# The first layer of a Fourier operator on raw channels: transforms ahead of the lift, the lift on the modes

## The chip, the cores and the metric

One Trainium2 chip, eight cores. Each core computes sixteen of the 128 images, with no exchange between cores. The metric is device time in microseconds of the slowest core; lower is better. Engines are named as the profile names them: PE (TensorE matmul), PEld (its weight loads), DVE (VectorE), ACT (ScalarE), POOL (GpSimd), SP (SyncE, which issues DMAs here); SPq, ACTq and POOLq are the engines' issuing of DMAs.

## The reference

What the change touches is the start of a Fourier neural operator with 32 channels (`width`) and 20 x 20 modes:

```python
x = coords @ fc0_w + fc0_b                    # coords (128, 64, 64, 3), the lift: 3 -> 32 channels
x = jnp.transpose(x, (0, 3, 1, 2))
for sw, cw, cb in four layers:
    x_ft = jnp.fft.rfft2(x, norm='ortho')     # in _spectral_conv
    out = jnp.einsum('bixy,ioxy->boxy', x_ft[:, :, :20, :20], sw)
    x1 = jnp.fft.irfft2(out_ft, s=(64, 64), norm='ortho')      # out placed in zeros
    x2 = jnp.einsum('bchw,oc->bohw', x, cw) + cb
    x = _gelu(x1 + x2)
```

Behind it come two dense layers (32 -> 64 -> 1), an attention-like block with a scan, a layer norm, a mixture of eight experts and a last layer norm (the tail). The lift is linear in the channels, as are the transforms: the modes of the lifted x are the lifted modes of the raw channels, with the bias at mode (0, 0) alone, and `x2` of the first layer is the raw x times `fc0_w cw`, with a bias of `fc0_b cw + cb`.

## The kernel before

A core holds x as 128 partitions (4 images' 32 channels) by 16,384 columns. Transforms are products with cosine and sine tables (`over_w`, `over_h`, `back_h`, `back_w`).

The lift of layer 0: x's raw channels are loaded four times over (`load_x`, L227 and L230), POOL and DVE split part of them into a rounded part and a rest (L721, L727, L1096, L1101), PE multiplies 16 blocks by `fc0_w` (`fc0`, L830), ACT and DVE evict with the bias (`x0`, L1002, L1089).

A layer then runs: half sums of x over W (`half_sums`, L279, on POOL; in layer 0 on DVE too), 32x32 block transposes on DVE (`turn`, L1078), 256 products over W (L853), evicted by ACT (L1018), 160 products over H (L873), evicted and transposed by DVE (L1130, L1136), 15 steps of mixing channels at each mode (L896), each against weights that POOL, and ACT for two steps, spread into blocks (`spread`, L294 and L290) from a stage that SP loads (`sw`). DVE evicts the mixed modes (L1145), DMAs from SP and ACT rearrange them (`load_v`, L313), PE transforms back over H (`back_over_h`, L910), evicted by DVE and ACT (L1154, L1038); then for each of 16 blocks PE runs the dense product (`channels`, L919) and the transform back over W (`finish`, L940) into one PSUM pair, and ACT evicts with Gelu (L1043) into x.

Each engine runs its own list in the order written, and waits on semaphores. PE waits for all four tables (`consts`) ahead of layer 0's products; SP loads x first, then the tables, then the weights of layer 0. From layer 1 on, POOL folds x as Gelu delivers it, while PE still finishes the layer before. The dense product of block n has four 64x64 products of 512 columns in the four quarters of the array.

Of the kernel before, what the change touches and what calls it, by code (L numbers as in the profile page):

```python
# [7 lines left out]
F32 = mybir.dt.float32  # L8
ALU = mybir.AluOpType
# [33 lines left out]
def dft_tables():  # L43
# [6 lines left out]
    over_h = np.zeros((2, HW, 4 * KR))  # L50
    h6 = over_h.reshape(2, HW, 2, 2, MODES, 2)
# [9 lines left out]
    for i in range(J):  # L61
        for odd in range(2):
            over_w[i, :, odd, 0, :, i // 2, i % 2], over_w[i, :, odd, 1, :, i // 2, i % 2] = cos[:32, odd::2], -sin[:32, odd::2]
    real = back_h.reshape(128, 128)
# [5 lines left out]
            "t_back_w": back_w.reshape(128, 128),  # L70
            "t_quads": np.repeat(np.eye(4), CH, axis=0)}


def build(nc, t, out):
    with ExitStack() as ctx:
# [7 lines left out]
        fc0_w = ctx.enter_context(nc.sbuf_tensor("fc0_parts", [128, 256], F32))[:, :]  # L83
        WORDS = 53208 - 256 - MODE_WORDS
# [7 lines left out]
        def take(n):  # L92
# [20 lines left out]
        xin = [Z[:, 4096 * o:4096 * o + 4096] for o in range(OCTS)]  # L113
# [16 lines left out]
        fc0_raw, fc_raw = modes[:, MODE_WORDS - 256:MODE_WORDS], S[:, 0:FC]  # L130
# [4 lines left out]
        x0_parts = [parts[:, i:i + 512] for i in (8192, 8704, 9216, 9728, 7168, 7680)]  # L135
# [7 lines left out]
        idle = W[0][:, 0:512]  # L143
        zero = take(1)


        X0_PARTS = (0, 1, 2, 3, 4, 5, 6, 7, 14, 15)
        X_PIECES = [(0, 1024 * i, 1024 * i + 1024) for i in range(4)] + [(1, 0, 2048), (1, 2048, 3072), (1, 3072, 4096)]
# [6 lines left out]

        xin_loaded = [sem(f"xin_loaded{i}") for i in range(len(X_PIECES))]
        fc0_loaded, fc0_cut, fc0_split, fc0_ps, x_dve = (sem(n) for n in ("fc0_loaded", "fc0_cut", "fc0_split", "fc0_ps", "x_dve"))
        xin_zeroed, idle_ready, xch_sb, xch_dve, xcl_sb, xcl_pool = (
            sem(n) for n in ("xin_zeroed", "idle_ready", "xch_sb", "xch_dve", "xcl_sb", "xcl_pool"))
# [3 lines left out]
        halves_sb, halves_dve, t_sb, y_ps, y_sb = (sem(n) for n in ("halves_sb", "halves_dve", "t_sb", "y_ps", "y_sb"))  # L163
# [32 lines left out]
        WARM_FIRST = 4  # L196
# [20 lines left out]
        def x_piece(c):  # L217
            o, c0 = divmod(512 * c, 4096)
            return [i for i, (a, b0, b1) in enumerate(X_PIECES) if a == o and b0 <= c0 < b1][0]

        def load_x(eng, pieces):

            for i in pieces:
                o, c0, c1 = X_PIECES[i]
                if o == 0 or c0 >= 512 * (X0_PARTS[8] - 8):
                    src = t["x"][o, :, c0:c1].rearrange("(o p) f -> o p f", o=1)
                    eng.dma_start(xin[o][:, c0:c1], src.to_broadcast([4, 32, c1 - c0])).then_inc(xin_loaded[i], 16)  # L227
                else:
                    eng.wait_ge(xin_zeroed, i - 3)
                    eng.dma_start(xin[1][0:32, c0:c1], t["x"][1, :, c0:c1]).then_inc(xin_loaded[i], 16)  # L230

# [1010 lines left out]
```

## Time and profile before

| | before |
|---|---|
| time of three runs | 659.83, 661.3, 663.93 us; median 661.3 |
| span of the profiled execution, slowest core (core 1) | 662.9 us; cores from 651.2 to 662.9 |
| PE busy | 559.9 us (84%) |
| DVE, ACT, POOL busy | 270.3, 265.7, 251.1 us |
| median of the dies' spans | 657.5 and 655.4 us |

The page gives the span of its execution and no time around it; the span lies 1.6 us above the median of the runs. Busy times are unions of an engine's instructions. A line number is that of the kernel file printed above; a line of a helper stands for all that call it. In rows with `[idle before <-releaser]` the bracket is the time that the engine stood still ahead of the first instruction, and what ended it.

### The profile page before, as it was taken

To read this page: it belongs to the slowest core of one execution; us is meant where nothing else is said; L and a number is where in the kernel's file an instruction comes from. 1 tells how busy PE (TensorE), PEld (TensorE's weight loads), DVE (VectorE), ACT (ScalarE), POOL (GpSimd) and SP (SyncE) were. 2 spreads that over 40 slices of the span, in tenths; PEclk is the share of its full clock that TensorE was granted. 3 is DMA by queue.
4 is the path that set the end of the run, shared out by engine and by line. 5 is a ranking of instruction groups with operands and counts; after the bars stand their busy time and mean duration, and the time that the engine had idled before them with its cause. 6 is when DMAs were issued, how large, how long until landed. Compare 5 with 4: busy or idle time off the path is not lost.

```text
span 662.9 us, 28505 instructions; the slowest of 8 cores (651.2 to 662.9 us)
## 1 busy us (share of the span) xinstructions
PE 559.9 (84%) x13517; PEld 422.4 (64%) x13517; DVE 270.3 (41%) x431; ACT 265.7 (40%) x402; POOL 251.1 (38%) x141
## 2 busy tenths in 40 slices
PE   5378596989889798999887999888889999987994
PEld 2137594867679587768876777888577742233563
DVE  4279854303284520237362023637211100068547
ACT  0366320253572124448211434731134467742542
POOL 2286824345580624657060665626000000035001
PEclk8597799899999979999898999989899999978987
DMA  3500002310000131000014100000510000000000
GB/s 90 148 21 2 18 31 64 100 44 4 5 7 3 47 116 45 4 4 8 3 27 137 44 4 4 9 3 23 161 62 5 4 3 0 1 0 1 0 1 16
DMA packets 7353, 21.04 MB, mean 32 GB/s; under 512 B 1028, under 2 KB 2436, under 8 KB 7076
## 3 DMA queue, kind: packets, MB, share of 16 engines
q1 hardware_dynamic: 6788, 18.39, 9.1%
q8 instruction: 106, 1.74, 1.1%
q10 hardware_dynamic: 384, 0.82, 0.5%
q0 software_dynamic: 64, 0.00, 0.1%
q14 instruction: 11, 0.09, 0.0%
HBM read 12.40 MB, written 0.26 MB: 19 GB/s over the span
## 4 chain that ended last, share of the span: by engine, by line
PE 63%; DVE 11%; POOL 8%; issue 6%; DMA 6%; ACT 2%; SPq 2%; ACTq 0%; DVEq 0%; POOLq 0%
PE ps L910 20%; PE ps L940 9%; PE ps L873 8%; PE ps L919 7%; POOL modes L279 6%; PE ps L982 5%; PE ps L853 4%; DMA arena<-x 3%; DMA modes<-modes 3%; PE ps L968 2%; PE ps L896 2%; DVE arena L1078 2%; DVE modes L279 2%; ACT arena L1043 2%; PE ps L371 1%
## 5 line engine op out<-in xcount | busy, mean ns | idle before, releaser
L279 POOL TENSOR_TENSOR modes<-arena 128x1024 f32<-128x1024 f32 x56 | 133.1, 2412 | 81.2 <-ACT arena L1043 43.9
L910 PE MATMUL ps<-arena,modes 128*32 128x128 f32 x4096 | 130.2, 284 | 14.7 <-DMA modes<-modes 13.0
L910 PEld LDWEIGHTS ps<-arena,modes 128*32 128x32 f32 x4096 | 114.5, 114 | 35.0 <-DMA modes<-modes 16.5
L1154 DVE COPY arena<-ps 128x512 f32<-128x512 f32 x64 | 44.3, 692 | 180.3 <-PE ps L910 110.4
L853 PE MATMUL ps<-arena 128*64 128x80 f32 x2048 | 82.0, 245 | 26.9 <-DVE arena L1078 26.5
L853 PEld LDWEIGHTS ps<-arena 128*64 128x64 f32 x2048 | 79.1, 148 | 31.1 <-DVE arena L1078 21.6
L940 PEld LDWEIGHTS ps<-arena 64*64 64x64 f32 x4096 | 76.5, 135 | 33.6 <-issue 32.5
L1043 ACT ACTIVATE arena<-ps,arena 128x1024 f32<-128x1024 f32 x64 | 70.4, 1115 | 62.3 <-PE ps L940 62.3
L1078 DVE STREAM_TRANSPOSE arena<-modes 128x1024 f32<-128x1024 f32 x64 | 75.1, 1219 | 49.7 <-ACT arena L1043 38.2
L1038 ACT ACTIVATE arena<-ps 128x512 f32<-128x512 f32 x64 | 38.3, 598 | 135.4 <-PE ps L910 135.4
L940 PE MATMUL ps<-arena 64*64 64x64 f32 x4096 | 78.0, 219 | 9.9 <-issue 9.7
L1018 ACT ACTIVATE modes<-ps 128x320 f32<-128x320 f32 x128 | 61.6, 483 | 44.2 <-PE ps L853 37.5
L919 PE MATMUL ps<-arena 64*64 64x512 f32 x512 | 72.3, 613 | 5.5 <-ACT arena L1043 4.0
L294 POOL TENSOR_TENSOR arena<-arena 128x1024 f32<-128x1024 f32 x20 | 40.1, 2040 | 54.4 <-DMA arena<-sw 54.4
L294 POOL TENSOR_TENSOR modes<-arena 128x1024 f32<-128x1024 f32 x16 | 29.8, 1892 | 67.4 <-PE ps L873 67.4
L873 PE MATMUL ps<-arena,modes 128*64 128x80 f32 x1280 | 54.0, 233 | 0.3 <-issue 0.3
L873 PEld LDWEIGHTS ps<-arena,modes 128*64 128x64 f32 x1280 | 53.5, 137 | 0.5 <-issue 0.5
L522 POOL TENSOR_TENSOR parts<-arena 128x512 fp32r<-128x512 f32 x2 | 2.5, 1263 | 119.3 <-DVE modes L1161 119.3
L1130 DVE COPY arena<-ps 128x320 f32<-128x320 f32 (+1 forms) x48 | 22.4, 480 | 43.1 <-PE ps L873 43.1
L1050 ACT ACTIVATE arena<-ps,arena 128x1024 f32<-128x1024 f32 x32 | 33.8, 1115 | 10.7 <-PE ps L982 10.7
L982 PE MATMUL ps<-arena,modes 64*128 64x512 f32 x128 | 31.5, 613 | 0.0
L919 PEld LDWEIGHTS ps<-arena 64*64 64x64 f32 x512 | 18.3, 136 | 17.8 <-issue 10.9
(139 smaller groups left out, 479.7 us busy)
## 6 DMA issues: line engine op xcount, KB each, us to landing
modes<-modes SPq DMA_DIRECT2D x56, 100.0 KB
arena<-sw SPq DMA_DIRECT2D x8, 640.0 KB, 4.7
arena<-x SPq DMA_DIRECT2D x5, 512.0 KB
arena<-tail_w SPq DMA_DIRECT2D x1, 1804.5 KB, 9.9
modes<-sw SPq DMA_DIRECT2D x4, 320.0 KB, 3.9
modes<-modes ACTq DMA_DIRECT2D x8, 100.0 KB
arena<-cwb SPq DMA_DIRECT2D x4, 64.5 KB, 1.9
arena<-x SPq DMA_DIRECT2D x1, 256.0 KB, 23.0
```

What stands on the lines that cost most here:

```text
L279: ops.tensor_tensor(halves[e % 6].rearrange("p (h w) -> p h w", w=32), src[:, 0], src[:, 1], ALU.subtract if odd else ALU.add).then_inc(do ...
L294: nc.gpsimd.tensor_tensor(dst, src.to_broadcast([128, 8, Q, CH]), own.to_broadcast([128, 8, Q, CH]), ALU.mult).then_inc(w_spread, 1)
L853: m = mm(o[p:p + 64, :, odd], T[u % 2][:, c0 + p // 64:c0 + 128:2], over_w[:, 80 * odd:80 * odd + 80], start=True, stop=True)
L873: m = mm(bank(F2_RING[n % 4])[p:p + 64, 2 * KR * c:2 * KR * c + 2 * KR], Y[:, c0:c0 + 64], over_h[:, 2 * KR * ri:2 * KR * ri + 2 * KR], st ...
L910: m = mm(bank(Z_RING[n % 2])[32 * part:32 * part + 32, 128 * c:128 * c + 128], V[qd][:, c0:c0 + 32], back_h[:, 128 * part:128 * part + 128 ...
L919: m = mm(bank8(OUT_PAIRS[n % 3] + i)[cols], cw[rows, rows], xcols(n, i)[rows], start=True, stop=False)
L940: m = mm(bank(OUT_PAIRS[n % 3] + i)[cols, 64 * h:64 * h + 64], Z[q, z0 + 64 * a:z0 + 64 * a + 64], back_w[q, q], start=False, stop=h == 7)
L982: ins = mm(bank(FC1_PAIRS[v % 3] + half), fc1_w[own(half)], fc_x(2 * v + half), start=True, stop=True)
L1018: nc.scalar.activation(dst[:, :, :, 2 * u:2 * u + 2], src, ACT.Identity).then_inc(y_sb, 1)
L1043: nc.scalar.activation(dst, src, ACT.Gelu, bias=cb).then_inc(x_ready, 2)
L1078: nc.vector.transpose(dst, src).then_inc(t_sb, 1)
L1154: nc.vector.tensor_copy(dst, src).then_inc(z_dve, 1)
```

## The change

Layer 0 no longer lifts x. Each core loads the three raw channels twice: once as rows with H on the partitions (`load_rows`, runs of one row of 64 values), for the transforms, and once as 12 rows (4 images x 3 channels) in four groups of partitions (`load_raw`), for the dense product. PE multiplies the rows by the table over H (`first_over_h`), then by the one over W (`first_over_w`), which gives the raw modes `Xraw`, 20 rows in each of four strips of 32 partitions. `lift` multiplies these by copies of `fc0_w` that DVE places with a mask (`lift_w`), in three parts, into the layout that the mixing reads; DVE adds the bias to mode (0, 0). The dense product takes the raw rows and `cw_raw`, which PE computes (`raw_channels`). The weights of the 15 mixing steps of layer 0 now lie in 15 tiles (`W0`), spread by POOL (8 steps), DVE (4) and ACT (3).

```diff
+        ON_DVE, ON_ACT = (3, 7, 11, 14), (4, 8, 12)
+        ON_POOL = [n for n in range(15) if n not in ON_DVE + ON_ACT]
+        def load_rows(eng, i):
+            for o in range(OCTS):
+                src = t["x"][o, 12 * i:12 * i + 12, :].rearrange("r (h w) -> h r w", w=HW)
+                dst = xh[64 * o:64 * o + 64, 768 * i:768 * i + 768].rearrange("p (r w) -> p r w", w=HW)
+                eng.dma_start(dst, src).then_inc(xh_loaded, 16)
+        def load_raw(eng):
+            for q in range(4):
+                for o in range(OCTS):
+                    for half in range(2):
...
+                        eng.dma_start(dst.rearrange("p (m f) -> p m f", f=512), src).then_inc(xr_loaded, 16)
...
         @block.sync
         def _(sp):
+            load_rows(sp, 0)
+            for i, (rows, n) in enumerate(((slice(0, 128), 128), (slice(128, 256), 128), (slice(256, 320), 64))):
+                sp.dma_start(stages0[i][0:n, :], t["sw"][0, rows]).then_inc(staged0[i], 16)
+            sp.dma_start(cwb, t["cwb"][0]).then_inc(layer_w, 16)
+            load_raw(sp)
+            for dst, name in ((back_h, "t_back_h"), (back_w, "t_back_w"), (over_w, "t_over_w"), (over_h, "t_over_h")):
+                sp.dma_start(dst, t[name]).then_inc(consts, 16)
...
         @block.tensor
+            def first_over_h():
+                pe.wait_ge(head_loaded, 48)
+                pe.wait_ge(xh_loaded, 64)
+                for k in range(2):
+                    for n in range(6):
+                        for i in range(2):
+                            c0 = 768 * i + 64 * (6 * k + n)
+                            m = mm(bank(A0_BANKS[k])[64 * i:64 * i + 64, 80 * n:80 * n + 80], xh[:, c0:c0 + 64], first_h,
+                                   start=True, stop=True)
+                    m.then_inc(a0_ps, 1)
+            def lift(tt):
+                if tt == 2:
+                    pe.wait_ge(lift_dve, 3)
+                    pe.wait_ge(lift_act, 4)
+                M = 128 if tt < 2 else 64
+                for k2 in range(2):
+                    for d in range(3):
+                        for q in range(4):
+                            rows, c0 = slice(32 * q, 32 * q + MODES), 768 * d + 128 * (2 * tt + k2)
...
+                            m = mm(o, lift_w[rows, c0:c0 + M], Xraw[rows, 160 * d:160 * d + 160], start=d == 0, stop=d == 2)
+                m.then_inc(lift_ps, 1)
+            first_over_h()
+            first_over_w()
+            raw_channels()
+            pe.wait_ge(b0_dve, 1)
+            pe.wait_ge(lift_ready, 3)
+            lift(0)
+            pe.wait_ge(raw_sb, 2)
+            lift(1)
+            lift(2)
             for l in range(LAYERS):
                 pe.wait_ge(consts, 16 * NCONST)
-                for u in range(4):
+                for u in range(4 if l else 0):
...
-                for n in range(12):
+                for n in range(12 if l else 0):
...
                 def channels(n):
                     for i in range(2):
+                        if l == 0:
+                            q = 32 * (i + 2 * (n % 2))
+                            m = mm(bank8(OUT_PAIRS[n % 3] + i), cw_raw[q:q + 12],
+                                   xr[q:q + 12, 512 * (n // 2):512 * (n // 2) + 512].rearrange("p (h w) -> p h w", h=8),
+                                   start=True, stop=False)
+                            continue
...
         @block.scalar
+            act.dma_start(first_h, t["t_first_h"]).then_inc(head_loaded, 16)
+            load_rows(act, 1)
...
+            act.dma_start(first_w, t["t_first_w"]).then_inc(head_loaded, 16)
...
+            act.wait_ge(a0_ps, 2)
+            nc.scalar.activation(*a0_step(1), ACT.Identity).then_inc(a0_act, 1)
...
         @block.vector
+            dve.wait_ge(head_loaded, 48)
+            for d in range(3):
...
+                nc.vector.tensor_tensor(lift_w[:, 768 * d:768 * d + 768].rearrange("p (s c) -> p s c", c=CH), mask, w0,
+                                        ALU.mult).then_inc(lift_ready, 1)
+            dve.wait_ge(a0_ps, 1)
+            nc.vector.tensor_copy(*a0_step(0)).then_inc(a0_dve, 1)
+            dve.wait_ge(b0_ps, 1)
+            nc.vector.tensor_copy(Xraw, bank(B0_BANK)[:, 0:480]).then_inc(b0_dve, 1)
+            for tt in range(3):
+                dve.wait_ge(lift_ps, tt + 1)
+                for q in (0, 2):
+                    nc.vector.tensor_copy(*lift_step(tt, q)).then_inc(lift_dve, 1)
...
+                dve.wait_ge(staged0[ON_DVE[tt] // 5], 16)
+                spread_first(nc.vector, ON_DVE[tt], w0_dve)
+            spread_first(nc.vector, ON_DVE[3], w0_dve)
```

On PE the start of the program was, before the change (L830 the lift, L853 over W, L873 over H, L896 the mixing, L919 the dense product, L910 back over H):

```order
L830 MATMUL ps<-arena,modes 128x512 x8
L853 MATMUL ps<-arena 64x2x40 x8
L830 MATMUL ps<-parts,fc_parts 128x512 x2
L853 MATMUL ps<-arena 64x2x40 x8
L830 MATMUL ps<-parts,fc_parts 128x512 x2
L853 MATMUL ps<-arena 64x2x40 x240
L873 MATMUL ps<-arena,modes 64x80 x160
L896 MATMUL ps<-arena 32x4x32 x40
L896 MATMUL ps<-modes,arena 32x4x32 x40
L896 MATMUL ps<-arena 32x2x32 x40
L919 MATMUL ps<-arena 64x512 x12
L910 MATMUL ps<-arena,modes 32x128 x288
```

And after the change (L848 over H, L860 over W, L866 to L871 the small products, L884 the lift, L968 the mixing, L991 the dense product, L982 back over H, L1018 back over W):

```order
L848 MATMUL ps<-arena 64x80 x24
L860 MATMUL ps<-arena 64x480 x4
L866 MATMUL ps<-arena 128x128
L870 MATMUL ps<-arena 128x128
L871 MATMUL ps<-arena 128x2
L884 MATMUL ps<-arena 128x20x8 x48
L884 MATMUL ps<-arena 64x20x8 x24
L968 MATMUL ps<-arena 32x4x32 x40
L968 MATMUL ps<-modes,arena 32x4x32 x40
L968 MATMUL ps<-arena 32x2x32 x40
L991 MATMUL ps<-arena 128x512 x6
L982 MATMUL ps<-arena,modes 32x128 x288
```

The 416 products over W and H of layer 0 and the lift's 32 have gone from ahead of the mixing, 103 others stand there, and the dense product of three blocks has 6 products in place of 12; the back transform follows as before.

On DVE, ahead of the copies of the mixed modes (L1215), the program after the change reads (L1160 the placing of `fc0_w`, L1164 and L1166 the evictions over H and W, L1170 those of the lift, L1176 the bias, L288 the spreads of weights):

```order
L1160 TENSOR_TENSOR arena<-arena 128x768 x3
L1164 COPY arena<-ps 128x2x120x2
L1166 COPY arena<-ps 128x480
L1170 COPY arena<-ps 128x80x4 x2
L1176 SCALAR_TENSOR_TENSOR arena<-arena 32x2x8
L288 TENSOR_TENSOR arena<-arena 128x1024
L1170 COPY arena<-ps 128x80x4 x2
L288 TENSOR_TENSOR modes<-arena 128x1024
L1170 COPY arena<-ps 64x80x4 x2
L288 TENSOR_TENSOR arena<-arena 64x8x64 x2
L1215 COPY modes<-ps 128x32x8 x10
L1215 COPY modes<-ps 128x32x4 x5
```

Before, folds, transposes and evictions over H stood there, and no spread of weights was on DVE; now the spreads stand between the evictions of the lift.

On SP's queue the DMAs ahead of `load_v` (L350) are, after the change:

```order
L296 DMA arena<-x 64x12x64 x2
L790 DMA arena<-sw 128x1280 x2
L790 DMA arena<-sw 64x1280
L791 DMA arena<-cwb 128x129
L306 DMA arena<-x 6x4x512 x16
L794 DMA arena<-t_back_h 128x512
L794 DMA arena<-t_back_w 128x128
L794 DMA arena<-t_over_w 128x160
L794 DMA arena<-t_over_h 128x160
```

The weights `sw` have moved from behind the tables to ahead of them, with the 16 raw pieces between.

## Rows read from the trace of the kernel before

**Rows 1.** The page: span.
```profile
span 662.9 us, 28505 instructions; the slowest of 8 cores (651.2 to 662.9 us)
```

**Rows 2.** Windows: us; busy of PE, PEld, DVE, ACT, POOL (instructions); PEclk, DMA share, GB/s.
```profile
0.00:114.74 114.74, 73.77 (x1148) 54.44 (x1148) 69.51 (x77) 37.14 (x67) 57.66 (x38) 0.81 0.19 53
114.74:233.24 118.50, 103.34 (x3249) 88.23 (x3249) 45.14 (x65) 46.34 (x71) 58.39 (x29) 0.98 0.11 32
...
470.68:662.90 192.22, 170.17 (x2625) 98.88 (x2625) 65.33 (x159) 92.24 (x124) 18.32 (x16) 0.94 0.06 19
```

**Rows 3.** The chain of waits, first stretch: start us, us, what.
```profile
13.31 21.94 DMA arena<-x
...
109.61 5.09 DMA modes<-modes
114.74 9.90 PE ps L910 x256
```

**Rows 4.** Timeline of the head: start us, us, engine line op, shapes, count.
```profile
15.34 1.28 ACT L1002 ACT_TABLE_LOAD   x1 [15.34 <-PE ps L830]
...
30.17 3.75 PE L830 MATMUL ps<-arena,modes 128*128 128x512 f32 x4 [8.06 <-DMA arena<-x]
...
38.83 7.03 PE L830 MATMUL ps<-arena,modes 128*128 128x512 f32 x16
38.84 1.53 DVE L279 TENSOR_TENSOR modes<-arena 128x1024 f32<-128x1024 f32 x1
```

**Rows 5.** Timeline, SP's queue: the issue of `load_v` in layer 0.
```profile
108.33 12.90 SPq L313 DMA_DIRECT2D modes<-modes  x14
```

**Rows 6.** Windows of single stretches, columns as in rows 2.
```profile
0.00:3.00 3.00, 1.54 (x2) 0.84 (x3) 1.70 (x2) 0.00 (x0) 1.55 (x7) 1.00 0.02 3
...
5.00:13.00 8.00, 2.94 (x5) 1.01 (x3) 1.66 (x2) 0.00 (x0) 2.08 (x2) 0.84 0.26 90
13.00:34.00 21.00, 8.28 (x13) 3.96 (x14) 6.64 (x10) 6.36 (x9) 4.11 (x4) 0.50 0.52 145
...
79.50:86.50 7.00, 5.76 (x160) 5.59 (x160) 1.14 (x2) 3.87 (x8) 0.58 (x1) 1.00 0.32 105
...
183.50:185.00 1.50, 1.50 (x50) 1.50 (x48) 1.50 (x2) 1.21 (x4) 0.73 (x1) 1.00 0.20 44
```

**Rows 7.** DMA issues: out<-in, queue, count, KB each, median us to landing.
```profile
arena<-sw SPq DMA_DIRECT2D x8, 640.0 KB, 4.7
...
arena<-cwb SPq DMA_DIRECT2D x4, 64.5 KB, 1.9
...
arena<-t_quads POOLq DMA_DIRECT2D x1, 2.0 KB, 6.8
```

**Rows 8.** DMA issues of the first 36 us alone, columns as in rows 7.
```profile
arena<-sw SPq DMA_DIRECT2D x1, 640.0 KB, 14.0
```

**Rows 9.** Timeline of PE where the two dense layers of the end alternate.
```profile
539.97 1.99 PE L982 MATMUL ps<-arena,modes 64*128 64x512 f32 x8
541.88 1.06 PE L968 MATMUL ps<-arena,modes 128*32 128x512 f32 x8
542.88 1.99 PE L982 MATMUL ps<-arena,modes 64*128 64x512 f32 x8
```

**Rows 10.** Groups by line and shape: busy us, mean ns, idle before.
```profile
L294 POOL TENSOR_TENSOR arena<-arena 128x1024 f32<-128x1024 f32 x20 | 40.1, 2040 | 54.4 <-DMA arena<-sw 54.4
...
L279 DVE TENSOR_TENSOR modes<-arena 128x1024 f32<-128x1024 f32 x8 | 20.0, 2504 | 0.2 <-PE ps L853 0.2
...
L294 POOL TENSOR_TENSOR arena<-modes,arena 128x512 f32<-128x512 f32 x16 | 16.1, 1037 | 0.5 <-DMA modes<-sw 0.5
...
L1145 DVE COPY modes<-ps 128x256 f32<-128x256 f32 x40 | 15.5, 421 | 0.3
L1130 DVE COPY arena<-ps 128x320 f32<-128x320 f32 x32 | 15.2, 485 | 38.9 <-PE ps L873 38.9
...
L1145 DVE COPY modes<-ps 128x128 f32<-128x128 f32 x20 | 5.6, 292 | 7.4 <-PE ps L896 7.4
```

More of the change, by code:

```diff
@@ L50, in dft_tables @@
     over_h = np.zeros((2, HW, 4 * KR))
+    first_w = np.zeros((2, HW, 2, 2, 32))
     h6 = over_h.reshape(2, HW, 2, 2, MODES, 2)
@@ L133, in build, with early @@
         fc1_w = fc_raw[:, 0:128]
-        x0_parts = [parts[:, i:i + 512] for i in (8192, 8704, 9216, 9728, 7168, 7680)]
         halves = [modes[:, MODE_WORDS - 2 * SF + 1024 * i:MODE_WORDS - 2 * SF + 1024 * i + 1024] for i in range(6)]
         quads = take(4)
-        idle = W[0][:, 0:512]
         zero = take(1)
-        X0_PARTS = (0, 1, 2, 3, 4, 5, 6, 7, 14, 15)
-        X_PIECES = [(0, 1024 * i, 1024 * i + 1024) for i in range(4)] + [(1, 0, 2048), (1, 2048, 3072), (1, 3072, 4096)]
+        cw_raw, cb_raw = take(128), take(2)
+        used = [0]
+        def early(n):
+            used[0] += n
+            assert used[0] <= 12288, used
+            return x[:, used[0] - n:used[0]]
+        xh, Xh, Xraw, first_h, first_w = early(1536), early(960), early(480), early(2 * KR), early(128)
+        picked, copies, lift_rows, lift_t, idle = early(24), early(128), early(128), early(128), early(512)
+        lift_all, lift_w = early(96), early(3 * 768)
+        stages0 = [stage, early(SW), early(SW)]
+        W0 = W + [T[0][:, 1024 * a:1024 * a + 1024] for a in range(4)] + [T[1][:, 0:1024]]
+        xr = x[:, 12288:16384]
         NCONST = 4
@@ L1107, in _ @@
+            spread_first(nc.vector, ON_DVE[3], w0_dve)
             for l in range(LAYERS):
-                for u in range(1, 4):
-                    if u == 1 and l:
-                        dve.wait_ge(x_ready, l * 32 + 24)
+                for u in range(1, 4 if l else 1):
+                    if u == 1:
+                        dve.wait_ge(x_ready, l * 32)
                     if u >= 2:
-                        dve.wait_ge(y_ps, l * 32 + 8 * (u - 1))
-                    if l == 0:
-                        fold_and_turn(u, 0)
-                        fold_and_turn(u, 1)
-                    else:
-                        for quarter in range(4):
-                            turn(l, u, quarter)
@@ L1121, in _ @@
-                for n in range(12):
+                        dve.wait_ge(y_ps, (l - 1) * 32 + 8 * (u - 1))
+                    for quarter in range(4):
+                        turn(l, u, quarter)
+                for n in range(12 if l else 0):
                     tt, k = divmod(n, 4)
```

374 lines of the change are left out of this document (184 added, 190 removed).

## The prediction

> **What bounds the kernel now.** The page's own execution spans 662.9 us on core 1; the three runs shown have a median of 661.3 us, 1.6 below it, and I take gains worked out in that trace off the median [rows 1]. I read the stretches first: cut at the four starts of the product over H on the way back (L910), the first layer costs 118.5 us from its start to the next (the two behind it 118.8 and 118.6), from the last start to the end it is 192.2, and what lies ahead of the first start is 114.7 us [rows 2]. In the 118.5 us TensorE is busy 103.3 at a granted clock of 0.98; in the first 114.7 it is busy 73.8 at 0.81. So the first stretch is the slack one.
>
> The chain of waits shows what that stretch consists of [rows 3]: the load of x (21.9 us of waiting in one entry), then folds, transposes, the products over W and H and the mixing one after the other, then 5.1 us of flight of the modes (`load_v`), and only then L910. `load_v` is issued at 108.33 [rows 5]: 6.4 us until the first L910 at 114.74.
>
> The change touches only what lies ahead of 114.7 us, and the dense product of layer 0 behind it. From the first L910 on, instructions, waits and DMAs stay as they were, so the question is: **when does layer 0 reach its first L910 in the new kernel?** I call that V. It was 114.7.
>
> **The change part by part.**
>
> *Removed ahead of V:* the lift (L830), its splitting on POOL and DVE, 28 ACT evictions, all folds and transposes of layer 0, 256 products over W and 160 over H. Nothing of it remains, so V is built up anew.
>
> *The raw rows land (H).* Four DMAs bring 3,072 runs of 256 bytes, two on SP's queue and two on ACT's; `first_h`, `first_w` and `lift_all` are on ACT's queue, the last two behind the rows, and PE waits for all. The trace has no run of 256 bytes. The nearest is cwb, 128 runs of 516 bytes: DMA share 0.20 x 16 engines x 1.5 us / 128 = 37.5 ns of an engine per run [rows 6]. 3,072 x 37.5 ns / 16 = 7.2 us. First bytes flowed at about 3 us [rows 6], and a cwb lands 1.9 us after its issue [rows 7]: 3.0 + 7.2 + 1.9, with a little for what stands behind on ACT's queue, gives **12.5**. Lower bound: by bytes (768 KB, where 640 KB of `sw` take 4.7 us with all latency [rows 7]) it would be 8.6, but `t_quads` on POOL's queue took 6.8 us to land, from an issue some 2 us into the span, and a third small table now follows it there: 9.5. Upper bound: every DMA as six cwb in a row, two deep on two queues: 3 + 2 x 6 x 1.9 = 26. I stay near the lower, since most of cwb's 1.9 us is not transfer.
>
> *Over H:* 24 products of the shape of L853, 48 instructions. Where the granted clock was 1.00, 160 of that kind kept PE busy for 5.76 us, 36 ns each [rows 6]. With PE waiting in the head the granted clock was 0.50 from 13 to 34 us [rows 6], which is the 1.2 GHz level; so 73 ns: **3.5**. ACT evicts the second half after a table load, which stands behind the wait: 1.28 [rows 4] + 0.6, a little above DVE's copies of 320 columns [rows 10], + handovers = **2.1**. DVE's three `lift_w` products and its half lie beside that.
>
> *Over W:* four products of 480 columns, two side by side. One of 512 took 1.7 us at the half clock (3.75 us for four instructions, two to a product, less the latency of the first) and 0.88 at the full one (7.03 for 16) [rows 4]: 2 x 1.7 x 480/512 = **3.2**; 6.4 if the halves do not overlap.
>
> *The small products for `cw_raw`,* with two ACT copies between, stand on PE ahead of the lift: three products of about 0.4 and ACT's 0.3 with handovers, **1.8**; nothing, at the least, if DVE's copy of `Xraw` covers it.
>
> *Lift on the modes:* 72 products of 160 columns, 20 rows each on four strips of rows. One alone would be 1.7 x 160/512 = 0.53 us at half clock, so 12.8 per 24 in series and 3.2 four abreast. No row shows four strips of rows. Two of 64 rows do run abreast: L982, four products in the 1.91 us to the start of the next group, where one alone is 0.88 [rows 4, 9]; four strips of columns do too, four products in 1.00 (L968). I take **4.0** for the first 24.
>
> *Then DVE sets the pace,* as it carries evictions and four spreads of weights in turn: two copies of 0.48 and the constant term, 1.3; the spread n = 3; two more copies of 1.0. The spread is a two-input operation beside POOL's: DVE's fold took 1.53 once and 2.5 in the mean, where POOL mostly ran the same [rows 4, 10]. I take 2.4 (1.5 alone). Sum **4.7**. The third part of the lift begins about there and ends 3.0 later, n = 7 (2.4) beside it: **2.6**. Its copies and two half spreads: 1.0 + 2.4 = **3.4**. Then 15 copies of the mixed modes, 10 x 0.42 + 5 x 0.29, **6.0** with the last handover [rows 10]. The flight of the modes: **6.4**.
>
> V = 12.5 + 3.5 + 2.1 + 3.2 + 1.8 + 4.0 + 4.7 + 2.6 + 3.4 + 6.0 + 6.4 = **50.2**, against 114.7: a gain of 64.5.
>
> *Costed at nothing:* POOL's eight spreads, 6 x 2.0 and 2 x 1.0 = 14 us [rows 10], from the landing of `sw` at about 15 to about 30; the mixing product that needs the last begins near 40. If `sw` lands over 10 us later, it costs what lies over. The constants now come last on SP's queue, behind 16 DMAs of raw pieces, and PE waits for them ahead of the mixing at about 36; 26 issues of 0.6 (SP's 14 of `load_v` took 12.9 us [rows 5], which includes blocking) end at 16 to 24, and I put the landing at 27.
>
> *Moved:* the dense product of layer 0 now has two products of 12 rows and 128 columns of output in place of four 64x64. By L982, a pair with the full width is 1.91 / 2 = 0.96; the old four, each in its quarter of the array, take one pass of 0.88 and a little. What is new is that two shapes alternate on PE sixteen times. Where two shapes alternate in the old kernel, L982 and L968 start 1.91 and 1.00 us apart [rows 9]; without any loss it would be 1.76 and 0.88 by the 0.88 of one product, so 0.1 is lost at a turn. I take 16 x 0.11 = **1.8**; 0 at the least, and 16 x 0.75 = 12 if two strips of 12 rows don't overlap.
> The Trainium skill, TensorEngine Tiling (Array Packing), Key Properties, says that a switch of tiling mode drains the engine. That speaks against this part; by the rule the 1.8 is needed, without it this term is 0 and the sum 596.8.
>
> Gain 64.5 - 1.8 = 62.7; 661.3 - 62.7 = **598.6 us**.
>
> **The rivals.**
>
> *A, the raw rows land late.* H = 26, the upper bound, everything else the same: 598.6 + 13.5 = 612.1. For it: 3,072 short runs are of a kind that the trace doesn't have, and the `sw` of the old head took 14.0 us to land where later ones took 4.7 [rows 7, 8]. Against: it stood behind x pieces that used only 0.26 of the engines [rows 6]. 0.15.
> The Trainium skill, DMA: Bandwidth & Descriptors, Specifications, gives 512 bytes as the least size for line rate; smaller ones become read-modify-write. By it a run costs more than its bytes, which points to this rival; no run of that size is in this trace.
>
> *B, the queue starves the mixing.* `sw` or the constants, with the raw pieces ahead, land at 46 in place of 36 at the latest: + 10, 608.6. For it: 14 issues of `load_v` held SP for 12.9 us [rows 5], and here 26 stand in a row. Against: 2.9 MB in all is 21 us even at the 136 GB/s of a 640 KB piece with its latency, which would end at 24. 0.10.
>
> *C, narrow strips don't overlap.* Lift in series: 12.8 in place of 4.0, two more parts at full clock + 4 each that no longer hide, + 3.2 over W, + 10 in layer 0's dense products: 598.6 + 8.8 + 8 + 3.2 + 10.2 = 628.8. L982 and L910 speak against it. 0.05.
>
> *D, all goes well.* H = 9.5 (-3), the clock at full in the head (half of 3.5, 3.2 and 4.0: -5.4), spreads not slowed by POOL (-2.7), no loss at the switches (-1.8): 585.7. The clock was low there before, so the whole of it is unlikely. 0.15.
>
> *E, slower than before.* The rows are not shared among engines but run one after the other: 3,072 x 37.5 ns = 115 us, H = 120, V = 158, 706 us. It decides once H passes 12.5 + 62.7 = 75, that is at 23 ns per run in series. The x pieces, with 4 as their slowest dimension, used about four of the 16 engines (share 0.26); the rows have 64 there, so a spread is to be expected. 0.02.
>
> **How the numbers follow.** Forecast 0.53 with 592 to 606; A 0.15, B 0.10, C 0.05, D 0.15, E 0.02. The range takes in A and B and all but the end of D: **586 to 613**. One per cent, 6.6 us, is about what a measurement of this kernel can tell from no change; every case but E is far beyond it: faster 0.97, same 0.01, slower 0.02.
>
> **What would show it.** Right: the first L910 (now L982) near 50 us, the layers behind it still 118 to 119 us; the product over H (L848) starting at 12 to 13; DVE without gaps from the first lift copy to the last mixed mode. Wrong: L848 waiting for x or ACT's small tables past 20 us (A); PE waiting at the mixing for POOL, for `sw` or the constants (B); lift instructions end to end and more than 1.2 us per dense pair (C); a layer 0 stretch behind V over 122 us, which would put a cost on the switches that I didn't see.

## The result and the profile after

The changed kernel takes **620.7 us** (median of four runs, 617.2 to 627.0) against 661.7 us for the kernel before on the same chip: ratio 0.9344, 95% interval 0.9299 to 0.9388. It is faster by 41 us; the forecast was 63 us, 598.6, with 586 to 613 as its range. So the direction was right and the time lies 7.7 us above the range. The ratio, here and in the table below, is taken from the fast runs of each kernel alone (in the run of 627.0 us two cores had a lower granted clock), so it differs a little from the quotient of the medians.

The page of the profiled execution (slowest core: core 5), its span and the chain of waits by line:

```profile
span 619.7 us, 26910 instructions; the slowest of 8 cores (601.5 to 619.7 us)
...
PE ps L982 21%; PE ps L1018 10%; PE ps L933 6%; PE ps L997 6%; POOL modes L272 5%; PE ps L1063 5%; DMA arena<-t_first_w 3%; DMA modes<-modes 3%; PE ps L915 3%; PE ps L991 3%; PE ps L1049 3%; PE ps L968 2%; ACT arena L1130 2%; PE ps L884 2%; DVE modes L1215 1%
```

A small table, `t_first_w`, holds 3% of the whole chain, 21.2 us. The same windows as in [rows 2], cut at each layer's first product over H on the way back (now L982), with the columns given there:

```profile
0.00:60.97 60.97, 33.51 (x467) 24.37 (x467) 19.51 (x33) 8.84 (x21) 17.35 (x16) 0.69 0.33 75
60.97:187.30 126.33, 113.55 (x3200) 92.55 (x3200) 45.13 (x65) 46.30 (x71) 58.34 (x29) 0.89 0.11 30
187.30:306.71 119.41, 104.85 (x3248) 89.55 (x3248) 45.20 (x65) 44.86 (x70) 58.39 (x29) 0.96 0.11 31
306.71:426.09 119.38, 103.39 (x3248) 89.23 (x3248) 45.12 (x65) 45.08 (x70) 58.38 (x29) 0.97 0.11 32
426.09:619.70 193.61, 170.97 (x2625) 101.69 (x2625) 65.28 (x159) 91.89 (x124) 18.30 (x16) 0.93 0.06 19
```

The first line is V: 61.0 us where 50.2 was forecast. The second is layer 0 behind it: 126.3 where 118.5 + 1.8 = 120.3 was forecast. PE is busy 10.2 us more there than in [rows 2] with 49 instructions fewer, and the granted clock is 0.89 in place of 0.98. In the forecast's terms the span should have been 662.9 - 62.7 = 600.2. The 19.5 us above it are 10.8 in V, 6.0 in layer 0, 1.4 in the two layers behind it and 1.4 at the end. The last two are within the spread between cores (115 to 120 and 191 to 195 us). The rest of the 22.1 us is that span and median stand differently here (+1.0) from before (-1.6).

**First miss: V.** PE's timeline up to the first L982 (start us, us, engine line op, shapes, count, idle before and its releaser):

```profile
24.61 3.47 PE L848 MATMUL ps<-arena 128*64 128x80 f32 x48 [17.39 <-DMA arena<-t_first_w]
31.50 3.47 PE L860 MATMUL ps<-arena 64*64 64x480 f32 x8 [3.42 <-DVE arena L1164]
34.90 0.79 PE L866 MATMUL ps<-arena 12*128 12x128 f32 x2
...
37.00 6.78 PE L884 MATMUL ps<-arena 20*128 20x160 f32 x96
...
60.97 5.25 PE L982 MATMUL ps<-arena,modes 128*32 128x128 f32 x132 [3.84 <-DMA modes<-modes]
```

DVE's timeline of the same stretch, from its first wait to the copies of the mixed modes:

```profile
24.66 6.21 DVE L1160 TENSOR_TENSOR arena<-arena 128x768 f32<-128x768 f32 x3 [23.11 <-DMA arena<-t_first_w]
30.80 0.64 DVE L1164 COPY arena<-ps 128x480 f32<-128x480 f32 x1
...
41.66 1.21 DVE L288 TENSOR_TENSOR arena<-arena 128x1024 f32<-128x1024 f32 x1
43.85 0.89 DVE L1170 COPY arena<-ps 128x320 f32<-128x320 f32 x2 [0.98 <-PE ps L884]
...
48.29 0.88 DVE L1170 COPY arena<-ps 64x320 f32<-64x320 f32 x2 [2.42 <-PE ps L884]
...
50.30 5.28 DVE L1215 COPY modes<-ps 128x256 f32<-128x256 f32 x15
```

And the DMA issues of the first 40 us (queue, count, KB each, median us to landing), which answer to [rows 7, 8]:

```profile
arena<-sw SPq DMA_DIRECT2D x2, 640.0 KB, 16.0
...
arena<-x ACTq DMA_DIRECT2D x2, 192.0 KB, 12.4
...
arena<-t_first_w ACTq DMA_DIRECT2D x1, 64.0 KB, 21.2
```

Both PE and DVE stand still until `t_first_w`, 64 KB, has landed, 21.2 us after its issue at 3.3. It is only the last to come: the rows are late too. The 12.4 us are the middle of two landings, and the slower of these two DMAs took 19.4 us, so that the last rows were there at 21.4 us (14.1 to 21.4 on the eight cores). From 24.6 on the head runs nearly as forecast.

**Second miss: layer 0.** PE where the dense products (L991) and the products back over W (L1018) of layer 0 alternate:

```profile
81.12 1.28 PE L1018 MATMUL ps<-arena 64*64 64x64 f32 x73 [0.76 <-issue]
84.04 2.03 PE L991 MATMUL ps<-arena 12*128 12x512 f32 x4 [1.64 <-ACT arena L1130]
86.00 1.99 PE L1018 MATMUL ps<-arena 64*64 64x64 f32 x64
87.92 2.08 PE L991 MATMUL ps<-arena 12*128 12x512 f32 x4
```

The same place in the kernel before, with L919 and L940:

```profile
138.34 1.09 PE L919 MATMUL ps<-arena 64*64 64x512 f32 x8 [1.61 <-ACT arena L1043]
...
140.18 1.04 PE L919 MATMUL ps<-arena 64*64 64x512 f32 x8
141.04 1.24 PE L940 MATMUL ps<-arena 64*64 64x64 f32 x64
142.02 1.12 PE L919 MATMUL ps<-arena 64*64 64x512 f32 x8
```

A block (from one dense product to the next) took 1.84 us and now takes 3.88. The granted clock of this stretch, core 5:

```profile
84.10:104.60 20.50, 20.50 (x384) 12.51 (x388) 0.00 (x0) 6.16 (x6) 4.65 (x2) 0.50 0.04 15
```

PE has no gap at all for 20.5 us, and the clock stays at 0.50, the 1.2 GHz level. Seven of the eight cores show such a stretch of 17 to 27 us; on core 6, where the clock stayed at 1.00 there, layer 0 took 118.2 us. PE pauses ahead of these groups in both kernels, until ACT's first Gelu is done (1.61 and 1.64 us), but before the change the clock stayed up.

The 16 blocks come in two halves of layer 0, eight each. The stretch at half clock is in the first half. In the second, the same products ran at a granted clock of 1.00 on all eight cores (on core 5 from 120.5 to 134.7 us), with a block in 2.15 us:

```profile
122.93 1.13 PE L991 MATMUL ps<-arena 12*128 12x512 f32 x4 [0.36 <-ACT arena L1130]
...
125.08 1.13 PE L991 MATMUL ps<-arena 12*128 12x512 f32 x4
```

So whatever these products do to the clock, they don't do it each time.

### The profile page after: what moved, and what is told of

Its sections match the earlier page's. It is cut to its first block, busy times and chain, and to the rows that moved or that the text cites. A ratio compares the mean times of both kernels' runs of the same rounds, so it can differ in the third digit from the quotient of the medians.

```text
span 619.7 us, 26910 instructions; the slowest of 8 cores (601.5 to 619.7 us)
## 1 busy us (share of the span) xinstructions
PE 526.3 (85%) x12783; PEld 397.4 (64%) x12783; DVE 220.2 (36%) x387; ACT 237.0 (38%) x356; POOL 210.7 (34%) x119
## 3 DMA queue, kind: packets, MB, share of 16 engines
q8 instruction: 100, 1.64, 1.1%
## 4 chain that ended last, share of the span: by engine, by line
PE 67%; DVE 10%; issue 7%; DMA 7%; POOL 5%; ACT 2%; ACTq 1%; SPq 0%; DVEq 0%; POOLq 0%
PE ps L982 21%; PE ps L1018 10%; PE ps L933 6%; PE ps L997 6%; POOL modes L272 5%; PE ps L1063 5%; DMA arena<-t_first_w 3%; DMA modes<-modes 3%; PE ps L915 3%; PE ps L991 3%; PE ps L1049 3%; PE ps L968 2%; ACT arena L1130 2%; PE ps L884 2%; DVE modes L1215 1%
## 5 line engine op out<-in xcount | busy, mean ns | idle before, releaser
L982 PE MATMUL ps<-arena,modes 128*32 128x128 f32 x4096 | 129.1, 284 | 18.1 <-DMA modes<-modes 14.5
L272 POOL TENSOR_TENSOR modes<-arena 128x1024 f32<-128x1024 f32 x48 | 112.9, 2384 | 83.8 <-ACT arena L1130 54.6
L982 PEld LDWEIGHTS ps<-arena,modes 128*32 128x32 f32 x4096 | 114.2, 114 | 37.6 <-DMA modes<-modes 18.0
L1018 PEld LDWEIGHTS ps<-arena 64*64 64x64 f32 x4096 | 78.9, 144 | 41.2 <-issue 41.1
L1018 PE MATMUL ps<-arena 64*64 64x64 f32 x4096 | 81.0, 229 | 11.2 <-issue 11.1
L1152 DVE STREAM_TRANSPOSE arena<-modes 128x1024 f32<-128x1024 f32 x48 | 56.2, 1219 | 45.8 <-ACT arena L1130 37.8
L915 PE MATMUL ps<-arena 128*64 128x80 f32 x1536 | 60.3, 243 | 12.5 <-DVE arena L1152 10.5
L915 PEld LDWEIGHTS ps<-arena 128*64 128x64 f32 x1536 | 58.5, 146 | 14.1 <-DVE arena L1152 11.5
L1107 ACT ACTIVATE modes<-ps 128x320 f32<-128x320 f32 x96 | 46.1, 482 | 24.4 <-PE ps L915 19.0
L997 PE MATMUL ps<-arena 64*64 64x512 f32 x384 | 52.2, 607 | 2.1 <-ACT arena L1130 2.1
L933 PE MATMUL ps<-arena,modes 128*64 128x80 f32 x960 | 40.3, 233 | 0.0
L331 POOL TENSOR_TENSOR modes<-arena 128x1024 f32<-128x1024 f32 x12 | 22.3, 1893 | 52.6 <-PE ps L933 52.6
L933 PEld LDWEIGHTS ps<-arena,modes 128*64 128x64 f32 x960 | 40.0, 137 | 0.0
L1137 ACT ACTIVATE arena<-ps,arena 128x1024 f32<-128x1024 f32 x32 | 33.8, 1113 | 10.7 <-PE ps L1063 10.7
L408 PE MATMUL ps<-arena 128*128 128x512 f32 x50 | 24.4, 626 | 0.0
## 6 DMA issues: line engine op xcount, KB each, us to landing
arena<-x ACTq DMA_DIRECT2D x2, 192.0 KB, 12.4
```

The costliest lines, as they stand in the source:

```text
L272: ops.tensor_tensor(halves[e % 6].rearrange("p (h w) -> p h w", w=32), src[:, 0], src[:, 1], ALU.subtract if odd else ALU.add).then_inc(do ...
L331: nc.gpsimd.tensor_tensor(dst, src.to_broadcast([128, 8, Q, CH]), own.to_broadcast([128, 8, Q, CH]), ALU.mult).then_inc(w_spread, 1)
L915: m = mm(o[p:p + 64, :, odd], T[u % 2][:, c0 + p // 64:c0 + 128:2], over_w[:, 80 * odd:80 * odd + 80], start=True, stop=True)
L933: m = mm(bank(F2_RING[n % 4])[p:p + 64, 2 * KR * c:2 * KR * c + 2 * KR], Y[:, c0:c0 + 64], over_h[:, 2 * KR * ri:2 * KR * ri + 2 * KR], st ...
L982: m = mm(bank(Z_RING[n % 2])[32 * part:32 * part + 32, 128 * c:128 * c + 128], V[qd][:, c0:c0 + 32], back_h[:, 128 * part:128 * part + 128 ...
L997: m = mm(bank8(OUT_PAIRS[n % 3] + i)[cols], cw[rows, rows], xcols(n, i)[rows], start=True, stop=False)
```

## The experiments

Two questions stay open in the trace. What held the last rows and `t_first_w`: the 16 raw pieces (their slowest dimension is 6), the weights `sw`, or the short runs themselves? And what keeps the clock low in layer 0: the pause ahead of it, or the products that now stand there? This table has all runs; they were measured on several chips, and the ratio is to the kernel before on the same chip. L848, V and layer 0's stretch are medians over the eight cores of one profiled execution; "half clock" counts the cores with over 10 us of granted clock 0.50 in layer 0's finish.

| kernel | us | ratio to before, 95% | L848 | V | layer 0 | half clock |
|---|---|---|---|---|---|---|
| changed | 620.7 | 0.934 (0.930 to 0.939) | 22.5 | 59.6 | 126.3 | 7 |
| raw pieces last | 621.1 | 0.935 (0.931 to 0.940) | 19.4 | 55.3 | 129.9 | 8 |
| `sw` late | 614.1 | 0.925 (0.920 to 0.929) | 13.0 | 48.9 | 129.7 | 8 |
| head's loads first | 607.3 | 0.916 (0.911 to 0.921) | 10.4 | 44.2 | 127.9 | 8 |
| Gelu's table early | 620.3 | 0.935 (0.928 to 0.942) | 21.4 | 56.0 | 127.4 | 7 |
| four 64x64 | 612.8 | 0.923 (0.918 to 0.928) | 21.5 | 58.9 | 118.3 | 0 |
| 32 rows | 618.4 | 0.935 (0.927 to 0.942) | 21.6 | 56.8 | 126.7 | 8 |
| 64 rows by 128 | 611.8 | 0.925 (0.918 to 0.932) | 20.7 | 55.7 | 119.5 | 0 |
| loads first, four 64x64 | 600.1 | 0.903 (0.899 to 0.907) | 10.3 | 43.2 | 117.4 | 0 |
| the same, table early | 596.6 | 0.899 (0.895 to 0.903) | 10.4 | 42.6 | 116.8 | 0 |

### Raw pieces last

```diff
             sp.dma_start(cwb, t["cwb"][0]).then_inc(layer_w, 16)
-            load_raw(sp)
...
                 sp.dma_start(dst, t[name]).then_inc(consts, 16)
+            sp.wait_ge(head_loaded, 48)
+            load_raw(sp)
```

> SP's order: the raw pieces go behind the constants and wait until the head's tables have landed. In the changed kernel t_first_w lands 21.2 us after its issue, in a stretch in which the 16 DMA engines are busy only 0.35 to 0.5 of the time, and PE waits for it until 24.6 us. Theory S (the raw pieces, whose slowest dimension is 6, sit on six engines and t_first_w's runs on those engines have to share with them): the first product over H (L848) starts at 15 to 16 us, V falls by 8 to 9, the time by 8 to 9 us (ratio about 0.987). Rival R (the short runs of the raw rows and of the small tables are slow by themselves, whatever else is on the queues): L848 stays at 24 to 25 and the time is the same.

Measured: no change in time. `t_first_w` still needed 14.7 us on core 5 and L848 started at 19.4 in the median, 3 us earlier; V fell by 4.3. Part of both is scatter: the runs further down that leave the rows, the tables and `sw` as they are have L848 at 20.7 to 21.6 and V at 55.7 to 58.9. PE's first product of the head on core 5, and the landing:

```profile
18.01 3.47 PE L849 MATMUL ps<-arena 128*64 128x80 f32 x48 [10.34 <-DMA arena<-t_first_w]
```

```profile
arena<-t_first_w ACTq DMA_DIRECT2D x1, 64.0 KB, 14.7
```

Theory S missed: the raw pieces are the small part. What V gained did not reach the time, since layer 0 became longer by 3.5: three cores had a second stretch of half clock, at 120 to 142 us.

### `sw` late, raw pieces early

```diff
-                sp.dma_start(stages0[i][0:n, :], t["sw"][0, rows]).then_inc(staged0[i], 16)
             sp.dma_start(cwb, t["cwb"][0]).then_inc(layer_w, 16)
             load_raw(sp)
+            sp.wait_ge(head_loaded, 48)
+            sp.wait_ge(xh_loaded, 64)
...
+                sp.dma_start(stages0[i][0:n, :], t["sw"][0, rows]).then_inc(staged0[i], 16)
```

> SP's order: rows, cwb, the 16 raw pieces at once, then a wait for the head's tables and raw rows, then sw and the constants. So the raw pieces are in flight beside the rows and first_w, and sw is not. With the raw pieces held back, t_first_w still took 14.7 to 16.1 us to land; with sw held back too, 6.2 to 7.5. Theory W (sw, whose long runs share the engines with the rows' short ones, is the larger part of the delay): L848 at 13 to 16 us, time some 6 to 10 below the changed kernel's 620. Rival P (either of them fills the queue alike; both must be gone): L848 at 18 to 22, time within 3 of 620.

Measured: L848 at 13.0, V 10.7 us lower, the time 6.6 lower. DMA issues, core 5:

```profile
arena<-x ACTq DMA_DIRECT2D x2, 192.0 KB, 6.9
...
arena<-t_first_w ACTq DMA_DIRECT2D x1, 64.0 KB, 9.7
```

Theory W holds: with `sw` out of the way the rows on ACT's queue land in 6.9 in place of 12.4 us in the median of two and `t_first_w` in 9.7 in place of 21.2, with all raw pieces still beside them. The Trainium skill, DMA: Bandwidth & Descriptors, Queues, rings and completion order, says that a DMA engine goes round the queues that have work and takes a whole packet from one before it goes to the next; by that rule short runs on ACT's queue wait behind `sw`'s long ones on SP's. The landing times agree with that; what is in a packet no run here shows.

Three cores of this run also show that the clock can fall in the second half, with no more than a short pause ahead of it. Core 0 (L993 is the dense product, L1020 the product back over W):

```profile
111.73 1.13 PE L993 MATMUL ps<-arena 12*128 12x512 f32 x4 [0.36 <-ACT arena L1132]
112.79 1.16 PE L1020 MATMUL ps<-arena 64*64 64x64 f32 x64
113.88 1.13 PE L993 MATMUL ps<-arena 12*128 12x512 f32 x4
114.94 1.99 PE L1020 MATMUL ps<-arena 64*64 64x64 f32 x64
```

PE had stood still for 0.36 us at 111.4, then it worked without a gap, and from the fourth row on each group of L1020 takes 1.99 in place of 1.16.

### The head's own loads first

```diff
+            sp.wait_ge(head_loaded, 48)
+            sp.wait_ge(xh_loaded, 64)
+            sp.dma_start(cwb, t["cwb"][0]).then_inc(layer_w, 16)
...
                 sp.dma_start(stages0[i][0:n, :], t["sw"][0, rows]).then_inc(staged0[i], 16)
-            sp.dma_start(cwb, t["cwb"][0]).then_inc(layer_w, 16)
-            load_raw(sp)
...
+            load_raw(sp)
```

> As the run with the raw pieces late, and in addition SP waits for the raw rows and all small tables before it issues cwb, sw, the constants and last the raw pieces, so nothing but the head's own loads is in flight up to then. Theory S with sw as a second part of the crowd: L848 at 10.5 to 12, V near 47, the time lower by about 13 us, unless the later sw starves the mixing (sw would land near 18 to 20, and its eight spreads on POOL end near 36, about when the third mixing product wants them: 0 to 3 us of that lost). Rival R (short runs slow by themselves): L848 stays past 20 us, and the time is the same or, since sw is later, longer.

Measured: 607.3 us, 13.4 less; L848 at 10.4 in the median. DMA issues, core 5:

```profile
arena<-sw SPq DMA_DIRECT2D x2, 640.0 KB, 8.2
...
arena<-x ACTq DMA_DIRECT2D x2, 192.0 KB, 6.9
...
arena<-t_first_w ACTq DMA_DIRECT2D x1, 64.0 KB, 7.5
```

The short runs are not what made the head late: alone, all 3,072 rows are there by 10.3 us and the tables by 10.9 on the slowest core. `sw` starts 9 us later, but lands in 8.2 us in place of 16.0: POOL begins its spreads at 18.2 in place of 16.5 us, and PE waits neither for them nor for `sw`. So holding it back cost nothing here.

### Gelu's table early

```diff
             act.wait_ge(biases_loaded, 16)
+            nc.scalar.activation(T[1][:, 2047:2048], biases[:, 0:1], ACT.Gelu)
             act.wait_ge(quads_loaded, 32)
```

> One small Gelu on ScalarE ahead of the head's waits, so that the two table loads (1.28 us each, one ahead of the eviction of the product over H, one ahead of layer 0's first Gelu at 81.6 us) stand beside other work. Theory G (PE's idle time at the start of finish(0), of which the table load is the most, lets the granted clock fall to 0.50, and the narrow products then run at that): the clock stays at 1.00 through finish(0) of layer 0, its 16 blocks take 2.15 us as in finish(1) in place of 4.0 at worst, and the time falls by about 9 us. Rival N (the clock falls there because of what the products themselves are, 12 rows of 128): the half clock stays for some 20 us in finish(0) and the time falls by about 2.6 us, the two table loads alone.

Measured: 620.3, no difference that could be told from none, and the half clock on seven cores. PE on core 5, where it had waited 1.64 us for ACT, and the granted clock behind that:

```profile
83.56 1.13 PE L991 MATMUL ps<-arena 12*128 12x512 f32 x4 [0.36 <-ACT arena L1131]
84.62 1.48 PE L1018 MATMUL ps<-arena 64*64 64x64 f32 x64
86.03 1.58 PE L991 MATMUL ps<-arena 12*128 12x512 f32 x4
87.55 1.99 PE L1018 MATMUL ps<-arena 64*64 64x64 f32 x64
```

```profile
86.60:103.60 17.00, 17.00 (x340) 10.92 (x340) 0.54 (x1) 5.65 (x6) 4.65 (x2) 0.50 0.01 3
```

The pause shrank to 0.36 us and the clock fell all the same: theory G falls. All eight falls in a second half (three with the raw pieces last, three with `sw` late, one in each of the two runs after it) have the same 0.36 us ahead of them. The 2.6 us of the two loads don't show, but the interval of this run (about 4.5 us to either side) could hide them.

### Four products of 64x64

```diff
-                            q = 32 * (i + 2 * (n % 2))
-                            m = mm(bank8(OUT_PAIRS[n % 3] + i), cw_raw[q:q + 12],
-                                   xr[q:q + 12, 512 * (n // 2):512 * (n // 2) + 512].rearrange("p (h w) -> p h w", h=8),
+                            for a in range(2):
+                                half, cols = slice(64 * i, 64 * i + 64), slice(64 * a, 64 * a + 64)
+                                m = mm(bank8(OUT_PAIRS[n % 3] + i)[cols], cw_pair[n % 2][half, cols],
+                                       xr[half, 512 * (n // 2):512 * (n // 2) + 512].rearrange("p (h w) -> p h w", h=8),
```

`cw_pair` holds `cw_raw` for even and odd blocks with zeros in between.

> The dense product of layer 0 as four products of 64 rows and 64 columns in the shape of the products over H beside it, of the same raw rows, with the remaining rows of each strip zero (VectorE clears them in the head; the raw pieces wait for that, some 4 us). It computes the same. Theory N (the 12-row products of another shape keep the granted clock down and lose time at every turn between shapes): layer 0's stretch from its first product over H to the next layer's falls from 126 to 118.5 to 119.5 us, no half clock in finish(0), blocks at 1.85 us, the time falls by about 7 us. Rival G (the gap ahead of finish(0) alone decides the clock): the half clock stays, blocks gain only what the turns cost, about 0.3 us at full clock, and the time falls by about 3 to 4 us.

Measured: 612.8, 7.9 less; layer 0 at 118.3, and the half clock on no core. Core 4, which has the longest span (L994 the dense product, L1021 back over W), and the clock:

```profile
90.33 1.03 PE L994 MATMUL ps<-arena 64*64 64x512 f32 x6
91.09 1.14 PE L1021 MATMUL ps<-arena 64*64 64x64 f32 x62
...
92.12 1.03 PE L994 MATMUL ps<-arena 64*64 64x512 f32 x6
```

```profile
85.85:99.18 13.33, 12.17 (x398) 8.08 (x397) 0.69 (x1) 7.07 (x7) 7.10 (x4) 1.00 0.02 6
```

A block is back at 1.79 us (90.33 to 92.12; the profile parts each group of eight in two). Theory N holds: what the dense products are decides whether the clock stays low.

### 32 rows, and 64 rows by 128

Two runs ask what it is in their form. The first takes all 32 rows of a strip, the second 64 rows, by 128 columns in both (the added rows are zero):

```diff
-                            m = mm(bank8(OUT_PAIRS[n % 3] + i), cw_raw[q:q + 12],
-                                   xr[q:q + 12, 512 * (n // 2):512 * (n // 2) + 512].rearrange("p (h w) -> p h w", h=8),
+                            m = mm(bank8(OUT_PAIRS[n % 3] + i), cw_raw[q:q + 32],
+                                   xr[q:q + 32, 512 * (n // 2):512 * (n // 2) + 512].rearrange("p (h w) -> p h w", h=8),
```

```diff
+                            half = slice(64 * i, 64 * i + 64)
+                            m = mm(bank8(OUT_PAIRS[n % 3] + i), cw_pair[n % 2][half],
+                                   xr[half, 512 * (n // 2):512 * (n // 2) + 512].rearrange("p (h w) -> p h w", h=8),
```

> The dense product of layer 0 keeps its shape of 128 columns of output on a strip of rows, but takes all 32 rows of the strip in place of 12, the other 20 being zero (cleared by VectorE in the head, as in the run with four products of 64x64). It computes the same. That run showed that the products' form sets the granted clock in finish(0). Theory T (the form of the tile does it: one strip of rows by 128 columns, taken in turn with 64x64 tiles): half clock in finish(0) as in the changed kernel, layer 0's stretch 126 to 128 us, time the same as the changed kernel's (620). Rival K (the 12 rows do it, few rows in use): the clock stays at 1.00, the stretch is 118 to 120, the time about 613.

> The dense product of layer 0 with 64 rows (the raw rows, the rest zero) by 128 columns of output, two side by side where the changed kernel has two strips of 32 rows by 128: a form that still differs from the 64x64 tiles it takes turns with, but whose two products together lie on all rows and columns of the array, as the four of 64x64 do. It computes the same. Theory A (taking turns between two forms is what lowers the granted clock): half clock for some 20 us in finish(0) again, layer 0's stretch 126 to 128, about 618 to 620 us. Rival B (the two strips leave the other half of the array unused, and that is what lowers it): the clock stays at 1.00, the blocks take about 2.15 us as in the changed kernel at full clock (the turns' cost stays), the stretch is 117 to 120, the time about 613.

Measured: with 32 rows nothing changes (618.4 us, half clock on all cores, layer 0 at 126.7). With 64 rows the time is that of the four 64x64 products, 611.8 us, and no core has a long stretch of half clock. First the 32 rows, core 0 (L993 the dense product), then the 64 rows, core 5:

```profile
84.89 1.99 PE L1020 MATMUL ps<-arena 64*64 64x64 f32 x64
86.80 2.08 PE L993 MATMUL ps<-arena 32*128 32x512 f32 x4
```

```profile
78.59 1.93 PE L993 MATMUL ps<-arena 64*128 64x512 f32 x4 [1.64 <-ACT arena L1136]
80.46 1.93 PE L1020 MATMUL ps<-arena 64*64 64x64 f32 x64
82.32 1.13 PE L993 MATMUL ps<-arena 64*128 64x512 f32 x4
...
84.47 1.13 PE L993 MATMUL ps<-arena 64*128 64x512 f32 x4
```

So it isn't the turns between two forms (theory A falls), nor the 12 rows as such (K falls): the clock stayed low where the products lie on two strips of 32 rows, and not where they lie on 64 rows each. On core 5 of the second run, and on cores 3 and 4, the clock did fall at the pause, but on core 5 it was back at the third row. Whether it is the strip's height or that half the array has no product in it, these runs can't separate.

The turns have a price too: at full clock a block takes 2.15 us with 64 rows by 128 (82.32 to 84.47) against 1.79 with one form throughout. The Trainium skill, TensorEngine Tiling (Array Packing), Key Properties, has a switch of mode drain the engine. The 0.36 us fit that, though they also hold what the two forms differ by without a turn. Of the 16 times 0.36 us only 1.2 is seen in layer 0's stretch (119.5 against 118.3), and the cores of these two runs spread wider than that (117.0 to 122.5 and 114.4 to 118.9).

### Both remedies, and the table on top

```diff
+            sp.wait_ge(head_loaded, 48)
+            sp.wait_ge(xh_loaded, 64)
...
+                                m = mm(bank8(OUT_PAIRS[n % 3] + i)[cols], cw_pair[n % 2][half, cols],
```

> Both remedies: the head's own loads alone in flight first, and the dense product of layer 0 as four products of 64x64 with zero rows. If the two are independent, 607.3 from the first and 620.3 - 612.8 = 7.5 from the second give 599.8 us: V 44 to 46, layer 0's stretch 117 to 119, no half clock in finish(0). If the second only worked because the first's delay gave the engines time (the clock differs with where finish(0) starts), the half clock comes back and it stays at 607.

> As the run with both remedies, and one small Gelu on ScalarE early, which takes both table loads off the waits. Theory: each of the two loads of 1.28 us stands alone on the path (one ahead of the eviction of the product over H, one ahead of the first Gelu of layer 0), so 2 to 2.6 us less than the run with both remedies, 597.5 us. Rival: VectorE's three lift_w products end later than ScalarE's eviction anyway and finish(0) is paced elsewhere, 0 to 1 us.

Measured: 600.1 us for both remedies, where 599.8 was expected of their sum (599.4 with the changed kernel's 620.7, where the expectation has 620.3); so the two add up. With the early table 596.6; the two intervals overlap, so the 3.5 us between them are likely but not shown. Core 6 with both remedies (the slowest; V and layer 0):

```profile
0.00:44.70 44.70, 30.28 (x480) 20.43 (x481) 23.08 (x36) 9.64 (x24) 18.17 (x16) 0.85 0.51 106
44.70:162.30 117.60, 103.49 (x3252) 88.49 (x3254) 45.18 (x65) 46.21 (x71) 58.41 (x29) 0.98 0.10 31
```

The kernel with the early table has the lowest time of all: ratio 0.899 to before.

## Why the prediction was wrong

**What bounded the kernel, and the plan.** Right: all of the gain came ahead of the first product back over H, V was the question, and the layers behind layer 0 stayed at 119.4 us on the slowest core (118.8 and 118.6 before).

**H, the landing of the raw rows: wrong, 12.5 forecast, 24.6 measured on the slowest core.** The step summed the rows' own runs, "3.0 + 7.2 + 1.9, with a little for what stands behind on ACT's queue", as though nothing else were in flight. But SP issues 1,600 KB of `sw` right behind its rows, from 2.3 us on, and these hold up what is on ACT's queue: with `sw` alone held back L848 starts at 13.0 in place of 22.5 in the median. The last rows came at 21.4 us and `t_first_w` 3.2 us behind them. The trace of the kernel before had shown the pattern: [rows 8] has a `sw` of 14.0 us beside x pieces. The prediction used that row in rival A only as a sign for slow short runs, and put `sw` in rival B, where it starves the mixing, not the head. Rival A came near in size (H = 26) with another mechanism: without the crowd H is 10.4, between the lower bound of 9.5 and the 12.5. Short runs do cost more than their bytes: on core 5 of the run with the head's loads first, 136 to 156 GB/s flowed from 4 to 8 us, while the rows were in flight, and 259 to 338 from 18 to 20 us, with `sw` and the tables; the DMA engines were busy in both. The rule weighed in rival A (the Trainium skill, DMA: Bandwidth & Descriptors, Specifications, runs under 512 bytes) agrees with that, but it is not what made H late: with nothing but the head's loads in flight the 3,072 runs of 256 bytes were in by 10.3 us.

**The terms behind H** on core 5, in the order of the sum: over H 3.47 (3.5 forecast). The eviction 3.4 (2.1): DVE's copy stood behind the three `lift_w` products, 6.21 us, which the step had put beside PE's work; they too waited for `t_first_w`. Over W 3.47 (3.2), small products 2.1 (1.8). From the lift to the last mixed mode 18.6 (4.0 + 4.7 + 2.6 + 3.4 + 6.0 = 20.7): the spreads on DVE took 1.21 to 1.27, not 2.4, as POOL had ended its own at 31.8, ten us before DVE's first. DVE did not set the pace all the way, as the step had said: it stood still for 0.98 and 2.42 us until PE's lift was done. The flight 5.4 (6.4). All of them together are 1.3 us less than forecast; C, that narrow strips don't overlap, is out: 96 instructions of the lift took 6.78 us at half clock, 3.4 per part (4.0 forecast).

**Dense products of layer 0: wrong, 1.8 forecast, 7.8 measured on the slowest core.** The term for sixteen turns came near what they cost, 1.2, but by luck: the step took one turn of 0.11 us for a block, where each block has two and lost 0.36, most of which the stretch does not show. And the step weighed only the turns; that PE, busy without a gap on products of two strips, stays at half the clock for 20 us was no term, no rival and no part of the range. It costs some 7 us: 126.7 against 119.5, 32 rows against 64 in the same turns. The last line of what was to be looked for, "a layer 0 stretch behind V over 122 us, which would put a cost on the switches that I didn't see", pointed to the place and to the wrong cause.

**B and E** did not come: PE waited for neither `sw` nor constants at the mixing, and the kernel is faster. With both misses mended the kernel takes 600.1, 1.5 us from the forecast's 598.6. That closeness is chance: on the slowest core (6) V is 5.5 us and layer 0 2.7 us below the forecast, and what lies behind layer 0, forecast to stay, is 5.9 us longer (435.6 against 429.7).

## What to carry to other kernels

When a change shortens the head, add up every DMA that is in flight then, on all queues, and not only those that are waited for; bulk that isn't needed yet can wait until the small tables have landed, which cost nothing here and gave 13 us. Where a product is made smaller, ask what it does to the granted clock of the stretch: products with fewer rows on two strips cost more here than the full form with zeros in it, although PE did less. And read how busy PE is together with its clock: here a PE without a gap was at half clock for 20 us.

## What was not expected of the hardware

A stretch in which PE has no idle time at all kept a granted clock of 0.50 for 20.5 us (84.1 to 104.6 on core 5), and it was the form of every second group of products, 12 or 32 rows by 128 columns on two strips, that went with it: 7 or 8 of 8 cores with that form in each of six runs, none with 64 rows by 128 or 64x64 in the same places. Filling the strips to 32 rows with zeros did not help, filling them to 64 did. The form alone does not settle it: in the second half of layer 0 the same products ran at a granted clock of 1.00 on 40 of the 48 cores of these six runs. What parts the eight from the 40, and why core 6 of the changed kernel escaped in the first half, stays open.
